# Sixteen input buffers for the first batch of a fused attention and gated FFN kernel, with the first weight loads moved back

### Which function is being tuned?

```python
xn = layernorm(x)                       # x: 16 x 2048 x 1024, float32
q, k, v = xn @ Wq.T, xn @ Wk.T, xn @ Wv.T          # 16 heads of 64
att   = softmax(causal(q @ k.T / 8))               # whole row
att_t = softmax(causal(q @ k.T / 8), own and previous block of 64)
out_t = att_t @ v
w     = scan over 32 blocks of sums of att * exp(index_decays), decayed by mega, normalised
kv    = einsum(w, k, v);  out_lin = q @ kv
s     = (sigmoid(tm) * out_t + (1 - sigmoid(tm)) * out_lin) @ Wc.T
g     = silu((silu(xn @ Wg.T) * (xn @ Wu.T)) @ Wd.T)  # int weights, scaled by 1/127
return x + s * g
```

### What was edited?

In the first batch each chunk of x has a buffer of its own: ten lie in a part of the pool that the first batch does not use before its main stage, six are the old ones. SyncE issues the first eight loads at the start; ScalarE issues load `lc + 8` right after normalisation `lc`, for the first eight, without the wait for its own normalisation. The first two weight loads wait for chunks 6 and 7 and not 3 and 5; the weight loads 2 to 7 wait for 4, 6, 8, 10, 12 and 14 normalisations and not for 6 to 11. The second batch keeps its six buffers; its weight loads count on four semaphores in pairs, so a pair has to be complete.

```diff
+        self.at = 40 * 1024
+        self.xin0 = [carve(D, F32) for _ in range(10)] + self.xin
...
-        g.wait_ge(s["x3"], 16)
         for p in range(8):
-            if p == 1:
-                g.wait_ge(s["x5"], 16)
-            if p >= 2:
-                g.wait_ge(s["lnx"], 4 + p)
+            if p == 0:
+                g.wait_ge(s["x6"], 16)
+            elif p == 1:
+                g.wait_ge(s["x7"], 16)
+            else:
+                g.wait_ge(s["lnx"], 2 * p)
             g.dma_start(out=self.wqk_sb[p], in_=self.wqkT[p]).then_inc(s["wp%d" % p], 16)
...
-        for lc in range(6):
+        for lc in range(8):
             self.sp_x(sy, 0, lc)
...
     def sp_wqk(self, sy, p):
-        sy.dma_start(out=self.wqk_sb[p], in_=self.scr_qk[p]).then_inc(self.sem["wr%d" % p], 16)
+        sy.dma_start(out=self.wqk_sb[p], in_=self.scr_qk[p]).then_inc(self.sem["wr%d" % (p // 2)], 16)
...
-        sy.dma_start(out=self.xin[lc % 6],
-                     in_=self.x[b, lc * 128:lc * 128 + 128, :]).then_inc(s["x%d" % (lc % 6)], 16)
+        sy.dma_start(out=self.x_buf(b, lc),
+                     in_=self.x[b, lc * 128:lc * 128 + 128, :]).then_inc(self.x_sem(b, lc), 16)
+
+    def x_buf(self, b, lc):
+
+        return self.xin0[lc] if b == 0 else self.xin[lc % 6]
+
+    def x_sem(self, b, lc):
+
+        return self.sem["x%d" % (lc % (8 if b == 0 else 6))]
 
     def x_count(self, b, lc):
 
-        return b * len(range(lc % 6, NCH, 6)) + lc // 6 + 1
+        return lc // 8 + 1 if b == 0 else lc // 6 + 3
...
-        a.activation(out=self.xt[lc % 2], in_=self.xin[lc % 6], func=AF.Identity,
+        a.activation(out=self.xt[lc % 2], in_=self.x_buf(b, lc), func=AF.Identity,
                      scale=self.rstd[q % 2][:, lc % 4:lc % 4 + 1],
                      bias=self.nmr[q % 2][:, lc % 4:lc % 4 + 1]).then_inc(s["lnx"], 1)
-        if 1 <= lc < 11:
+        if b == 0 and lc < 8:
+            a.dma_start(out=self.x_buf(b, lc + 8),
+                        in_=self.x[b, (lc + 8) * 128:(lc + 8) * 128 + 128, :]).then_inc(self.x_sem(b, lc + 8), 16)
+        if b > 0 and 1 <= lc < 11:
             a.wait_ge(s["lnx"], it)
...
-        v.wait_ge(s["x%d" % (lc % 6)], 16 * self.x_count(b, lc))
+        v.wait_ge(self.x_sem(b, lc), 16 * self.x_count(b, lc))
...
-                t.wait_ge(s["%s%d" % (("wp", "wr")[b], p)], 16)
+                t.wait_ge(*((s["wp%d" % p], 16) if b == 0 else (s["wr%d" % (p // 2)], 32)))
```

More of the change, by code:

```diff
@@ L200, in __init__ @@
         self._alloc_psum()
-        names = ["const", "su_a", "su_v", "su_p", "vself", "aself", "pself",
+        names = ["const", "su_a", "su_v", "su_p", "vself", "aself",
                  "wv", "wvr", "wst", "wc", "cl", "cs0", "cs1", "cs2", "cs3", "cd0", "cd1", "cd2", "cd3",
@@ L209, in __init__ @@
                  "fy0", "fy1", "fy2", "fy3", "sh", "xh", "s", "sx", "xo"]
-        names += ["wp%d" % i for i in range(8)] + ["wr%d" % i for i in range(8)] + ["lc%d" % i for i in range(4)] + ["pd%d" % i for i in range(4)] + ["x%d" % i for i in range(6)] + ["fx%d" % i for i in range(8)] + ["fg%d" % i for i in range(4)] + ["fo%d" % i for i in range(8)]
+        names += ["wp%d" % i for i in range(8)] + ["wr%d" % i for i in range(4)] + ["lc%d" % i for i in range(4)] + ["pd%d" % i for i in range(4)] + ["x%d" % i for i in range(8)] + ["fx%d" % i for i in range(8)] + ["fg%d" % i for i in range(4)] + ["fo%d" % i for i in range(8)]
         self.sem = {n: nc.alloc_semaphore("s_" + n) for n in names}
@@ L893, in act_xt @@
                 a.wait_ge(s["go%d" % j], 16 * 16 * b)
-        a.activation(out=self.xt[lc % 2], in_=self.xin[lc % 6], func=AF.Identity,
+        a.activation(out=self.xt[lc % 2], in_=self.x_buf(b, lc), func=AF.Identity,
                      scale=self.rstd[q % 2][:, lc % 4:lc % 4 + 1],
                      bias=self.nmr[q % 2][:, lc % 4:lc % 4 + 1]).then_inc(s["lnx"], 1)
-        if 1 <= lc < 11:
+        if b == 0 and lc < 8:
+            a.dma_start(out=self.x_buf(b, lc + 8),
+                        in_=self.x[b, (lc + 8) * 128:(lc + 8) * 128 + 128, :]).then_inc(self.x_sem(b, lc + 8), 16)
+        if b > 0 and 1 <= lc < 11:
             a.wait_ge(s["lnx"], it)
-            a.dma_start(out=self.xin[(lc + 5) % 6],
-                        in_=self.x[b, (lc + 5) * 128:(lc + 5) * 128 + 128, :]).then_inc(s["x%d" % ((lc + 5) % 6)], 16)
+            a.dma_start(out=self.x_buf(b, lc + 5),
+                        in_=self.x[b, (lc + 5) * 128:(lc + 5) * 128 + 128, :]).then_inc(self.x_sem(b, lc + 5), 16)
     def act_setup(self, a):
@@ L1180, in dve_stats @@
         mv = self.mv[q % 2]
-        v.wait_ge(s["x%d" % (lc % 6)], 16 * self.x_count(b, lc))
+        v.wait_ge(self.x_sem(b, lc), 16 * self.x_count(b, lc))
         bn = self.bn[:, 12 * k:12 * k + 12]
         ch.ready()
-        ch.did(v.bn_stats(out=bn[:, 0:6], in_=self.xin[lc % 6][:, 0:512]))
-        ch.did(v.bn_stats(out=bn[:, 6:12], in_=self.xin[lc % 6][:, 512:1024]))
+        ch.did(v.bn_stats(out=bn[:, 0:6], in_=self.x_buf(b, lc)[:, 0:512]))
+        ch.did(v.bn_stats(out=bn[:, 6:12], in_=self.x_buf(b, lc)[:, 512:1024]))
         ch.ready()
```

### What does the profiler show before the change?

The page is one execution under the profiler, slowest core; times in us unless marked ns, Lnnn a source line. Parts: engine busy times, 40 slices in busy tenths (PEclk is TensorE's granted clock), DMA queues, the critical chain, the costliest instruction groups (busy, mean ns, idle before and its releaser), DMA issues.

```text
span 2231.7 us, 60303 instructions; the slowest of 8 cores (2207.1 to 2231.7 us)
## 1 busy us (share of the span) xinstructions
PE 2096.9 (94%) x21120; PEld 1103.3 (49%) x21120; DVE 1662.0 (74%) x3402; ACT 1267.1 (57%) x3171; POOL 205.7 (9%) x281
## 2 busy tenths in 40 slices
PE   3899998999999999999877999999999999999998
PEld 2444544545555555545433445555555555555543
DVE  4456887768988998887344348998899899889823
ACT  2336765566767776664112257777777677777510
POOL 1000011010001001000240000000000100000015
PEclk9999999999999999999988999999999999999999
DMA  8886699966466546666896564645454464454678
GB/s 200 217 197 151 149 219 218 238 166 198 131 155 178 157 130 170 183 154 181 258 298 231 208 173 126 216 122 163 142 160 132 129 206 122 143 163 148 155 219 278
DMA packets 161925, 400.80 MB, mean 180 GB/s; under 512 B 52384, under 2 KB 69024, under 8 KB 159904
## 3 DMA queue, kind: packets, MB, share of 16 engines
q1 hardware_dynamic: 139776, 317.24, 47.9%
q0 software_dynamic: 13696, 52.44, 12.7%
q10 hardware_dynamic: 8160, 27.27, 3.8%
HBM read 329.76 MB, written 109.05 MB: 197 GB/s over the span
## 4 chain that ended last, share of the span: by engine, by line
PE 81%; DMA 13%; DVE 2%; issue 2%; ACT 1%; SPq 1%; ACTq 0%; DVEq 0%; POOLq 0%
PE ps_xy L1806 27%; PE ps_xy L1824 14%; PE ps_s L1682 7%; PE ps_s L1566 6%; PE ps_pm L1753 5%; PE ps_xy L1587 4%; PE ps_pm L1713 4%; DMA pool<-wguT 3%; PE ps_xy L1566 3%; DMA scr_gu<-pool 2%; PE ps_s L1533 2%; DMA pool<-x 1%; PE ps_pm L1682 1%; PE ps_pm L1723 1%; PE ps_xy L1533 1%
## 5 line engine op out<-in xcount | busy, mean ns | idle before, releaser
L1806 PE MATMUL ps_xy<-pool 128*128 128x512 bf16 x3072 | 794.5, 383 | 26.7 <-DMA pool<-wguT 19.4
L1025 ACT ACTIVATE pool<-ps_s,nm 128x1024 bf16<-128x1024 f32 (+5 forms) x512 | 485.3, 949 | 182.0 <-DVE nm L1294 177.8
L1294 DVE TENSOR_REDUCE nm<-ps_s 128x1 f32<-128x1024 f32 (+5 forms) x512 | 514.3, 1011 | 94.2 <-PE ps_s L1682 92.0
L1806 PEld LDWEIGHTS ps_xy<-pool 128*128 128x128 bf16 x3072 | 283.3, 98 | 330.3 <-issue 62.2
L1824 PE MATMUL ps_xy<-pool 128*128 128x512 bf16 x1536 | 382.0, 381 | 9.1 <-DMA pool<-wdT 5.4
L1398 DVE TENSOR_TENSOR pool<-pool 128x1024 bf16<-128x1024 bf16 (+7 forms) x768 | 370.3, 526 | 12.8 <-PE ps_pm L1753 10.7
L1682 PE MATMUL ps_s<-pool 128*128 128x512 bf16 (+2 forms) x960 | 253.1, 351 | 3.9 <-ACT pool L1025 3.2
L1824 PEld LDWEIGHTS ps_xy<-pool 128*128 128x128 bf16 x1536 | 141.4, 98 | 159.9 <-issue 19.3
L1753 PEld LDWEIGHTS ps_pm<-pool 128*128 128x128 bf16 x4352 | 164.1, 98 | 59.4 <-issue 1.4
L1010 ACT ACTIVATE pool<-ps_s,nm 128x128 bf16<-128x128 f32 x512 | 180.2, 379 | 14.7 <-PE ps_pm L1713 14.4
L1566 PE MATMUL ps_s<-pool 128*128 128x512 bf16 x688 | 160.9, 391 | 20.4 <-DVE pool L1216 13.5
(11 more groups left out here) (121 smaller groups left out, 2456.2 us busy)
## 6 DMA issues: line engine op xcount, KB each, us to landing
pool<-scr_gu SPq DMA_DIRECT2D x168, 512.0 KB, 4.1
pool<-scr_wd SPq DMA_DIRECT2D x56, 768.0 KB, 6.8
pool<-qtD SPq DMA_DIRECT2D x64, 256.0 KB, 7.4
pool<-x SPq DMA_DIRECT2D x64, 256.0 KB, 8.4
out<-pool ACTq DMA_DIRECT2D x62, 256.0 KB, 6.5
pool<-wguT POOLq DMA_DIRECT2D x24, 512.0 KB, 12.3
scr_gu<-pool SPq DMA_DIRECT2D x24, 512.0 KB, 11.6
pool<-x ACTq DMA_DIRECT2D x20, 512.0 KB, 9.4
```

Of the source, the lines that this page charges most:

```text
L1025: a.activation(out=self.E[:, e0:e0 + w], in_=self.ring[sl][:, 0:w], func=AF.Exp, bias=self.nm[hp][:, j:j + 1], accum_out=self.acc[hp][:, j ...
L1294: ch.did(v.tensor_reduce(out=self.nm[n % 2][:, j:j + 1], in_=self.ring[sl][:, 0:w], axis=AXX, op=ALU.max, negate=True), s["mx"], NPC * n + ...
L1806: mm = t.matmul(self.ps_x if part == 0 else self.ps_y, self.wgu[U % NWG][:, 1024 * part + 128 * dc:1024 * part + 128 * dc + 128], self.xb[ ...
```

### How fast was the old version?

| | us |
|---|---|
| median of 3 runs (2222.85 to 2228.69) | 2228.61 |
| the profiled execution | 2233.24 |
| its span, core 5, the slowest | 2231.7 |
| spans of the 8 cores | 2207.1 to 2231.7 |
| TensorE busy | 2096.9 (94%) |
| VectorE busy | 1662.0 (74%) |
| ScalarE busy | 1267.1 (57%) |
| chain that ended last: TensorE, transfers | 81%, 13% |

### Faster or slower?

Run time stayed within half a per cent, down by 0.37%.

The change makes the kernel faster: the ratio of its runs to those of the kernel before is 0.9963, 95% interval 0.9951 to 0.9975. On the 2228.61 us of before that is 8.2 us (5.6 to 10.9); the median of all 18 runs is 2222.82 us, beside 2228.65 us of all 18 runs of before. The ratio leaves out executions in which four or eight cores ran at a lower clock, and the profiled execution of the change was one (cores 0 to 3 at 0.95 to 0.96, the others at 0.98 to 0.99), so its rows are read on cores 4 to 7, and a second trace, of a later execution with all cores at 0.98 to 0.99, stands beside it.

A forecast was written before the change was run, and what follows sets the result against it. TensorE, busy 94% of the span, was the bound, so only its idle time could give: 11 us from x plus the shorter k store made 14 to 15, taken as 13 to 14: 2215 us, range 2204 to 2226.

The forecast's parts named there:

- The wait for chunk 6 goes, the projection starts 6.4 us sooner.: At the first projection: VectorE's 6.4 us wait for chunk 6 goes, so it starts near 36 us and not 42.2.
- The waits of 1.7 us for chunk 11 and 3.1 us for chunk 12 go: Before the first q tile is stored: these two waits for x go as well, making 11 us with the chunk 6 wait.
- The k store that holds the third q tile gets 5 us shorter.: At the third q tile: the k store's 17.6 us hold shrinks by 5 us, one or two hidden by the projection.
- The sum is 14 to 15 us at the steady projection.: At TensorE's steady projection: gains on x and the k store sum to 14 to 15 us.
- Nothing after it has a fixed time, so it lasts.: After the steady projection: nothing has a fixed time, so the 14 to 15 us gain stays to the end.
- The danger that was named, late weights: First and last two weights take 15.6 us, TensorE waits some 4 us for two: 2237 us; slower by over 0.3%, 0.05.

### Why the time fell as forecast, and why by less

The main cause of the gain is that TensorE no longer waits long for x or for a k store in the first 95 us: ten more x buffers bring x early, and the later weight loads leave the transfers free for x and for the first stores. The first projection starts at 36.4 us and not at 42.4 (means of eight cores), the load of the v weights is issued at 96.7 us and not at 112.2, and the main stage, which follows the projection, starts at 166.4 us and not at 179.2 in one trace of the change, at 167.9 on cores 4 to 7 of another. The time fell by 8.2 us (5.6 to 10.9); 13 to 14 were forecast. The part of the shortfall whose cause is shown, 3 to 5 us, is a k store held behind the load of the v weights.

- *The wait for chunk 6 goes, the projection starts 6.4 us sooner.* Held in the mean of eight cores: 6.0 us. On core 5, whose rows the forecast used, it was 5.2 (42.17 to 37.00): with eight loads of x issued at the start and not six, the wait at the start for the second chunk grew from 6.74 to 7.86 us. And it is not the buffers alone: with the old buffers and only the weights later it started at 36.5 us, with the buffers and the old weight conditions at 37.0. Loads of x and of weights stood in each other's way, and parting them either way is enough for this term.
- *The waits of 1.7 us for chunk 11 and 3.1 us for chunk 12 go; with the first term, 11 us before the first q tile is stored.* Held nearly: on core 5 that store is issued at 49.14 us and not at 58.50, 9.4 us, 5.2 of them from the first term and 4.2 of the 4.8 from this one. This needs the buffers: with the weights alone moved, TensorE waited 9.0 us for the normalisation of chunk 8 on one core, and the kernel won 4.0 us.
- *The k store that holds the third q tile gets 5 us shorter.* Held: 12.9 us and not 17.6 on core 5. This needs the later weights: with the buffers and x loads alone changed, the store was awaited for 21 us on one core, TensorE stood there for 7.2 us, and the kernel won 6.0 us.
- *The sum is 14 to 15 us at the steady projection.* Held: the third q tile starts 13.9 us sooner on core 5, and, in the mean of eight cores, the load of the v weights leaves 15.5 us sooner.
- *Nothing after it has a fixed time, so it lasts.* This step failed. In the kernel before, the last weight tile left some 40 to 49 us ahead of the v weights; now it leaves 14 to 16 us ahead of them, with a store of normalised x and k stores between. A k store then lands only when the 2 MB load of the v weights has: on one core VectorE waited 16.2 us for it and TensorE 7.9. From the issue of that load to the main stage every core needed 66.7 to 67.6 us before; with the change they need 67.2 to 72.5 in one trace and 67.7 to 76.5 on four cores of the other. So some 3 to 5 of the 15.5 us are given back.

With the load of the v weights cut into four and spread over the next q tiles, all cores need 66.7 to 66.8 us, the main stage starts at 163.3 us, and the kernel is 14.9 us faster than before (ratio 0.9933, interval 0.9907 to 0.9959). That is close to the forecast without the step that failed, but in part by chance: a store of transposed k is late just behind that point, and TensorE waits there for 4.1 us (mean of eight cores) and not for 1.6.

The danger that was named, late weights, was real in its mechanism and wrong in its place: TensorE never waited for a weight tile, it waited for a store behind the weights. Nor would moving them forward have helped: with weights 5 to 7 at their old places the wait behind the v weights vanished (66.7 to 67.0 us), but the first k store was held instead, from 51.8 to 69.6 us on one core, and the kernel won 6.5 us.

The traces show when a load of the v weights in one piece begins to cost. Before the change, and with the weights at their old places, the k store issued some 5 us behind that load landed 18.9 to 22.0 us after the load's issue, and the stretch to the main stage took at most 67.6 us. In the second trace of the change the same store landed 21.6 to 25.4 us after the load's issue, and TensorE lost 0 to 4.1 us, the more the later the store. What differs ahead of the load: before, the 1 MB store of normalised x that goes out ahead of it took 5 us and had landed 3.6 to 4.2 us when the load was issued; in that trace it took 7.7 to 12.7 us and was still in flight on five of the eight cores. On the core that stood for 7.9 us, in the other trace, it landed 5 us behind the issue of the load, and even the k store ahead of the load was caught. The last weight tile and the stores behind it were not moved apart, so which of them sets the load back is not shown. Issued 34 us later, in one piece and with the store of normalised x landed, the load still held a k store, and the longest wait of TensorE for it was 0.4 to 4.2 us.

Of what the start of the main stage gains, the time keeps most: with the buffers and x loads alone 6.0 of 7.5 us, with the later weights alone 4.0 of 3.8, with the last weights early 6.5 of 9.1, with the v weights later 10.5 of 12.6, and with them in four 14.9 of 15.9; with the change itself it is 8.2 of 11.2 or 12.8, by the trace. In the five variants the rest lies within the intervals of the times, and in the last two TensorE's longer wait at the start of the main stage (4.5 and 4.1 us, 1.6 before) can account for it. For the change both values lie above the interval (5.6 to 10.9); one comes from an execution of 2214.27 us, quicker than most, and for the rest no cause is shown.

### What carries over to other kernels?

When loads are brought forward, look for the next bulk transfer and ask which small stores will be in flight when it is issued, sooner than before: with a store ring two deep, a store that took 16 us cost TensorE 0.1 us here on one core, and one that took 24 us cost it 7.9 on another. A bulk load that nobody needs for 60 us can be cut and spread rather than put at one point; here that was worth some 6 us more (14.9 and 8.2, with intervals that overlap a little). And try each half of such a change alone: here the halves gave 6.0 and 4.0 us, and each took away the wait that stopped the other.

### What did the runs show of the hardware?

- A 256 KB store has no fixed time. In the stretch from 80 to 135 us the median k store of core 7 took 3.7 us to land before the change and 8.2 with it, and the one issued 2.1 us ahead of the v weights was awaited for 24 us (95.42 to 119.4). It was issued before that load and landed with it: the load took 21.0 us from 97.5, that is to 118.5. Before the change, with nothing large in flight, the k store issued 2.5 us ahead of that load landed in 2.4 to 3.7 us on every core, and the first one behind it in 14.3 to 16.6. The Trainium skill, page "DMA: Bandwidth & Descriptors", section "Queues, rings and completion order", says that a DMA engine takes turns among its queues packet by packet and that a semaphore's increment lands only after every earlier write of that engine, across its queues. By that rule, the end of a store that is in flight beside a bulk load can follow the load's; the trace agrees with it, but no run here tells it from plain sharing of the engines.
- A wait of TensorE costs more than itself. After the 7.9 us without a matmul the next 16 took 5.26 us and not 3.62. The granted clock of that core was 1.00 (2.4 GHz) up to 118 us, 0.50 (1.2 GHz) from 120 to 124 us, and 1.00 again from 127 us.
- Neighbouring cores (0 and 1, 2 and 3, and so on) end apart. With the load cut in four they end at 2194.6 and 2209.2, 2188.9 and 2205.4, 2206.1 and 2190.3, 2200.7 and 2213.9 us, though all eight began the main stage within 1.9 us (162.6 to 164.5). The time of the slowest core thus holds some 13 to 17 us that arise after the stretch that this change touches. In each pair the later core is the one that waited longer at the start of the main stage (6.4 and 2.7, 6.0 and 1.1, 4.6 and 1.1, 8.8 and 2.5 us), which makes 3.5 to 6.3 us of it; the rest was not tried.
